# Side rows of the distance matmul in two fp32r halves, silu written back to its bank, GpSimd making all low halves of the expert weights

### Which function is being tuned?

```python
# layer 0, mixture of experts, computed densely for every token
#   all experts' rows lie in 46 tiles of 128 rows (2 tiles shared, 44 routed)
expert_out = vmap(lambda gw, uw, dw: silu(x @ gw.T) * (x @ uw.T) @ dw.T)(Wg, Wu, Wd)
routed = einsum('eth,te->th', expert_out, rw)          # rw: routing weight per token and expert
# layer 1, attention over a causal window of 64 keys, 8 heads of 16
diff = k_windows - q_h[:, :, None, :]
dist = sqrt((diff * diff * m_h).sum(-1) + 1e-8)        # m_h: metric of the head
neg_d, loc = top_k(-dist, 32)
infl = exp(-neg_d_positive); context = sum(infl * v[loc])
```

### What was edited?

Four things change. (1) The side rows of the distance matmul become fp32r: each length of a query or key is stored as a high half and a remainder in separate rows, so that 128 partitions are used in place of 56; ScalarE makes the high halves, VectorE the remainders, and the constant rows are loaded once and written to `La` and `Ra` by ScalarE. (2) On even expert steps silu is written back to its PSUM bank, and VectorE multiplies it there by `Rb` into `S` (which empties the bank) before the product with `U`. (3) GpSimd makes `Wlo` of all 184 steps; VectorE made those of every fourth. (4) The expanded queries of the last batch are all made by GpSimd. The `ORDER` strings are new throughout.

```diff
-SIDE = GT * NH
-AUX = SIDE + NH + TQ
+NEAR = 2 * SIDE
+MASK = NEAR + 2 * NH
...
-        Pk = sb("Pk", [SIDE + NH, PADK + T])
-        La = sb("La", [AUX, NG, 128])
-        Ra = [sb(f"Ra{i}", [AUX, GT, WK]) for i in range(2)]
+        Pk = sb("Pk", [MASK, PADK + T], FR)
+        PQ = sb("PQ", [NEAR, 128], FR)
+        La = sb("La", [128, NG, 128], FR)
+        Ra = [sb(f"Ra{i}", [128, GT, WK], FR) for i in range(2)]
...
-        def split_on_vector(n):
-            return n % 4 == 3
...
         def queries_on_vector(b, g):
-            return g % 2 == 1
+            return g % 2 == 1 and b < B - 1
...
# TensorE: experts, downs, distances
-                        pe.wait_ge("wlo_v" if split_on_vector(n) else "wlo_p", split_count(n))
+                        pe.wait_ge("wlo", n + 1)
...
-                    if weighted(m):
-                        pe.wait_ge("tw_v" if weight_on_vector(m) else "tw_p", weight_count(m))
+                    if weighted(m) and not weight_on_vector(m):
+                        pe.wait_ge("tw_p", weight_count(m))
...
-                    pe.wait_ge(empty(bank("pq", b)), nth("pq", b) + 1)
+                    pe.wait_ge("la", 2 * b + (1 if g < 2 else 2))
...
# VectorE: weights of even steps, lengths
-                        dve.wait_ge(empty(bank("u", n)), nth("u", n) + 1)
-                        tt(s[:, :], s[:, :], Rb[k][:, :], ALU.mult).then_inc(sems("tw_v"), 1)
+                        dve.wait_ge("silu", weight_count(n))
+                        if n >= RING:
+                            dve.wait_ge("down", n - RING + 1)
+                        emptied(tt(s[:, :], Rb[k][:, :], ps("g", n)[:, :], ALU.mult), "g", n)
...
+            def lengths_of_keys(b):
+                yield
+                dve.wait_ge("pk_hi", b + 1)
+                t = filled("nm", b)
+                emptied(stt(Pk[NEAR:, PADK:], Pk[NEAR:, PADK:].bitcast(F), K("negside")[NEAR:MASK, :], t[NEAR:MASK, :],
+                            ALU.mult, ALU.add), "nm", b)
...
-                q = t[0:SIDE, 0:128].rearrange("p (g t) -> p g t", g=NG).unsqueeze(2).to_broadcast([SIDE, NG, NH, TQ])
-                a = tt(La[0:SIDE, :, :].rearrange("p g (h t) -> p g h t", h=NH), q, pick4, ALU.mult)
-                emptied(a, "pq", b)
+                a = emptied(stt(PQ[:, :], PQ[:, :].bitcast(F), K("negside", NEAR), t[0:NEAR, 0:128], ALU.mult, ALU.add),
+                            "pq", b)
...
+                for g in (slice(0, 2), slice(2, NG)):
+                    n = g.stop - g.start
+                    q = PQ[:, :].bitcast(F).rearrange("p (g t) -> p g t", g=NG)[:, g, :].unsqueeze(2)
+                    tt(La[0:NEAR, g, :].rearrange("p g (h t) -> p g h t", h=NH), q.to_broadcast([NEAR, n, NH, TQ]),
+                       pick4[:, g, :, :], ALU.mult).then_inc(sems("la"), 1)
+                    yield
...
# ScalarE: silu, lengths
-                    if n >= RING:
-                        sc_.wait_ge("down", n - RING + 1)
-                    emptied(act(S[n % RING][:, :], t[:, :], ACT.Silu), "g", n)
+                    if weighted(n) and weight_on_vector(n):
+                        act(t[:, :], t[:, :], ACT.Silu).then_inc(sems("silu"), 1)
+                    else:
+                        if n >= RING:
+                            sc_.wait_ge("down", n - RING + 1)
+                        emptied(act(S[n % RING][:, :], t[:, :], ACT.Silu), "g", n)
...
-                a = emptied(act(Pk[SIDE:, PADK:], t[SIDE:SIDE + NH, :], ACT.Copy), "nm", b)
+                act(Pk[NEAR:, PADK:], t[NEAR:MASK, :], ACT.Copy).then_inc(sems("pk_hi"), 1)
+                yield
+                t = filled("pq", b)
+                if b > 0:
+                    sc_.wait_ge("la", 2 * b)
+                act(PQ[:, :], t[0:NEAR, 0:128], ACT.Copy).then_inc(sems("pq_hi"), 1)
...
# GpSimd: splits
             def splits():
                 for n in range(total):
-                    if n < WRING - 1 or not split_on_vector(n):
-                        yield
-                        split(n)
+                    yield
+                    split(n)
```

More of the change, by code:

```diff
@@ L40 @@
     "sp":
-        "vvvvvvvvvvvvvvvvvvvvvvvvvvvvsvvsvsvvvvssvss",
+        "vvvvvvvvvvvvvvvvvvvvvvvvvvvvvsvsvvvvvsvssss",
     "pe":
[L43 to L51, removed]
-    "dve":
[L53 to L60, removed]
@@ L61 @@
-    "act":
[L62 to L68, removed]
+        "yeyeyeeeemaeaemayasasemseeaemmamseeeeemeeeemeemeeemmeeeumeemaeauameeueaueyeeymemeyeememmeemmeeeeeeem"
@@ new lines @@
+        "ememmeeemeeeemmmeeemyeemeemeemeeeeeememmeeesmmsmmeeseeemseemmeeeeememeeyeeeymeeeeyhemmmeemeememmeeee"
+        "ehmeeehmmeeheehmeehheemmhemymhemhaeeeeadeededmmmeeeamameaeeedemeeetdmemeadtedeeeamtmtemedmemeeetemet"
+        "emteeteemmtmeeemeemeemeaeeaetatmemetmmeeteeateemmsmeseesteemseeeteemteetmhmmeeeytymeemymteeeehememmh"
+        "heeemehhemeeememhyeehmmeeheameeehemedeadedeaeeedamadmaetadeeeetmmemmeeemedmmemeeeetemtmmteedtaeemata"
+        "eemeeamtemtseeeemteeeemmtmseteeemteeteeesmmeeemmtmseemeeetmaeteheeaeemmaeeetaeeaemmhtaehameeetmmeehh"
@@ new lines @@
+        "eehhmeheeemmmmhaeeheeeadeeemdememmeemdeemdaeemmdtatdfemeeemeeeemmdtmeemtdeeeeemmeeetemtmtmteeeetemem"
+        "eemetmeteeetmeemeemteeeeemmtmeeeeeeetmmmtmmtfhtftftfhfhfhhffhhffhfhhfdfffddfdtdffttdfdtfdttftftffttt"
+        "tfftfftffttftttt",
+    "dve":
+        "yyyycyyyyyyyyceyyyyyyyyyyayyeycyayyyyyymyeemaeaeyyameaemeaemeeumueuameuuuuueaeumeauemyeyeymyeyyyyyyy"
+        "ymeeyyemeeyyyymeyeyymemeeeyymeeyymeemeeyymeemeemeemeeeemeyyeyyhhyhmheyyeymyyyehhemeyemeyyyyyhyeyomee"
+        "yyhmehehhhymehahhehameeokmeekkkkkamkeemoekkkkemeaokegkkkkkmeagekmakkeegmkegkkekamkeekmekagkemekkemeg"
+        "kkkkekgamekaekygmkekkeyegyemyyegemehhhehmgehhyyeygmyyeyyyyeyymhyyyoeeyymyyyyyeehmehhheyhmehaehhmeehm"
+        "oeakkokkkkaeakkmeaokegkkmekekmeakeamekekagkkgkmekkemkkkeakegakkmegkemeemegkkkkegmekekgmekkekmekgkeke"
+        "eagmeheahhhmeemhheaeagahmeegameoahehhahhmeemehhehhmeeomkeekkkomkkeakagokekmeekkmekekkkkmekemkegekkgm"
+        "ekgkkekkgmeekmekegkkmeegkkkmeekmkkekgemekekmeegkkghhhhghhghfhhhhhhhhhkkkkkkfkkkkkkkkgkkkgkkkkkkgkkkg"
+        "gkkkfkkkkkkkkgggkkkgkgfggg",
@@ new lines @@
+    "act":
+        "xxyxyyxeeccexexxayassesxeyaxseexxexxeeexexxaeexexaauxeuexuuyuexyexxexeexxxeexexexexexxeexxeyxeexxeee"
+        "xexyexexsxsexesexexxexexesxyexeyxemexxeehxxxeeexxehexhxexehxheehhheyhxxxhhexkxenkkexnknkeneaxaxeexnk"
+        "exnkxeenxgkxneangenxxexexxeengexnegexxxeaxxeexaeexaxgexexegxexssexesexxeygemsxxxegexeyyxhexxeexhehhe"
+        "xxexexehxhhheyxxehexxhhkkeeknexnnknxanakxnekkxenaegkexxxenenxexexeagxnexxegeanxanexexgexexesxexegxse"
+        "exgexxxseeexxexsegmxexexexaxegaehxxehaehxexehxhexhhaheexxheahehkkxxknaexekennxenxexxknnengxkkfexekxe"
+        "enngenxxxeexexxexengngeexxxeexxgeexxexexegexexexeegmgfhfhhfhhfhhfhhhhkfnnfkknnnnkkfnnnngkfkngnknnfgn"
+        "nfgfgfgffgg",
@@ L69 @@
     "pool":
[L70 to L73, removed]
+        "lllylllammaalllaallmallamlmlllalmlmlyymlllmllmllmllmlmlyllmllmllmlmllmllmllmlllmllmlyyllmllmlllmllml"
@@ L74 @@
+        "homllmlymhlllllommolmllqalmlolqlmlmaaqallalmplaqlmlmlaqlmlllalmpqllmlqmllmlplqlmlmllllmyylpllmlmholl"
+        "mlylmlhmlllmlolollaqolaammmlqlaamllalalmqmplallqmlqllmlplmlmlqlmlmlllqpmllmqllllmllmallmpaaaallahoml"
+        "mlahallmlolmlmlomlllqolmllmqmqlllmllplmqlmlqlmpllmlllmqllmlqlpmlmmqphoohoooqoqooqpqqpqqqp",
 }
@@ L76 @@
 _at = 0
-for _n, _w in (("ident", 128), ("bd", 128), ("tri", 64), ("neglo", 1), ("ones", 128), ("heads", NH + 128), ("pick", 128),
+for _n, _w in (("ident", 128), ("bd", 128), ("tri", 64), ("neglo", 1), ("ones", 128), ("heads", 2 * NH + GT * NEAR), ("pick", 128), ("negside", 1),
                ("eps8", 1), ("even", 1), ("odd", 1), ("sel", 128), ("quarter", 4)):
@@ L98, in constants @@
     one = (p[:, None] // HD == h[None, :]) * 1.0
-    tiles = np.einsum("ij,ph->pijh", np.eye(GT), one).reshape(128, GT * SIDE)
-    put("heads", np.concatenate([one, tiles], axis=1))
-    put("pick", (np.arange(SIDE)[:, None] % NH == p[None, :] // TQ) * 1.0)
+    tiles = np.einsum("ij,ph->pijh", np.eye(GT), one).reshape(128, GT, 1, SIDE).repeat(2, 2).reshape(128, GT * NEAR)
+    put("heads", np.concatenate([one, one, tiles], axis=1))
+    put("pick", (np.arange(NEAR)[:, None] % NH == p[None, :] // TQ) * 1.0)
+    put("negside", (p[:, None] // SIDE == 1) * -1.0 + ((p[:, None] >= NEAR + NH) & (p[:, None] < MASK)) * -1.0)
     put("sel", (p[:, None] % 16 == p[None, :] // 8) * 1.0)
@@ L109, in extras @@
 def extras():
[L111 to L116, removed]
+    lhs = np.zeros((128, 128), np.float32)
+    rhs = np.zeros((128, GT, WK), np.float32)
+    t, k, p = np.arange(TQ), np.arange(WK), np.arange(128)
+    lhs[NEAR:MASK] = np.arange(2 * NH)[:, None] % NH == p[None, :] // TQ
+    lhs[MASK:MASK + TQ] = t[:, None] == p[None, :] % TQ
+    rhs[0:NEAR] = (np.arange(NEAR)[:, None] % SIDE // NH == np.arange(GT)[None, :])[:, :, None]
```

(97 more changed lines are left out.)

### Where does the old version spend its time?

The page is one execution under the profiler, slowest core; times in us unless marked ns, Lnnn a source line. Parts: engine busy times, 40 slices in busy tenths (PEclk is TensorE's granted clock), DMA queues, the critical chain, the costliest instruction groups (busy, mean ns, idle before and its releaser), DMA issues.

```text
span 737.9 us, 12696 instructions
## 1 busy us (share of the span) xinstructions
PE 667.7 (90%) x3984; PEld 443.9 (60%) x3984; DVE 596.5 (81%) x2527; ACT 414.0 (56%) x759; POOL 367.5 (50%) x406
## 2 busy tenths in 40 slices
PE   3899999999999999999899999999999999889722
PEld 2555676666556666666556676666666566677621
DVE  3888657987986999899938999948759999549983
ACT  2555245467566847466557575454877463478600
POOL 2157255656553766456535955646634666222220
PEclk9999999999999999999998999999999999999955
DMA  9930000000000000000000000000100000010101
GB/s 288 365 95 1 0 1 0 1 0 1 23 12 1 10 11 18 8 13 17 17 1 1 11 13 16 14 6 2 25 9 10 16 13 16 4 42 26 34 19 28
DMA packets 25727, 21.99 MB, mean 30 GB/s; under 512 B 1920, under 2 KB 23596, under 8 KB 25148
## 3 DMA queue, kind: packets, MB, share of 16 engines
q1 hardware_dynamic: 25660, 21.18, 9.6%
HBM read 18.95 MB, written 2.23 MB: 29 GB/s over the span
## 4 chain that ended last, share of the span: by engine, by line
PE 48%; DVE 37%; issue 4%; POOL 4%; ACT 3%; DMA 2%; SPq 1%; DVEq 0%; ACTq 0%; POOLq 0%
PE bank_X L512 13%; PE bank_A L512 12%; PE bank_G L512 11%; PE bank_U L512 10%; DVE S L809 9%; DVE Wk L1233 9%; DVE m L1230 6%; DVE GWk L809 2%; DMA vw<-vscratch 2%; SPq L414 1%; DVE rr L809 1%; POOL S L1550 1%; DVE hg L817 1%; DVE Wlo L809 1%; PE bank_X L521 1%
## 5 line engine op out<-in xcount | busy, mean ns | idle before, releaser
L512 PE MATMUL bank_A<-S,WdT 128*128 128x512 f32 x368 | 188.0, 613 | 2.1 <-POOL S L1550 1.2
L1550 POOL TENSOR_TENSOR Wlo<-Wgu,Whi 128x256 fp32r<-128x256 f32 x138 | 110.1, 804 | 112.9 <-ACT Whi L1293 112.7
L1550 POOL TENSOR_TENSOR S<-S,Rb 128x512 f32<-128x512 f32 x88 | 117.4, 1335 | 94.7 <-DVE S L809 94.3
L809 DVE TENSOR_TENSOR S<-S,bank_U 128x512 f32<-128x512 f32 x184 | 124.0, 679 | 43.4 <-PE bank_U L512 27.2
L1293 ACT ACTIVATE S<-bank_G 128x512 f32<-128x512 f32 x184 | 107.7, 595 | 89.5 <-PE bank_G L512 80.0
L1293 ACT ACTIVATE Whi<-Wgu 128x256 fp32r<-128x256 f32 x184 | 74.9, 414 | 93.4 <-PE bank_U L512 83.2
L512 PE MATMUL bank_U<-xH,Whi 128*128 128x512 f32 x184 | 96.2, 523 | 9.1 <-DVE S L809 8.8
L512 PE MATMUL bank_G<-xH,Whi 128*128 128x512 f32 x184 | 98.3, 534 | 3.9 <-POOL Wlo L1550 2.1
L512 PEld LDWEIGHTS bank_A<-S,WdT 128*128 128x128 f32 x368 | 66.0, 192 | 40.0 <-issue 22.3
L1233 DVE MATCH_REPLACE8 Wk<-m,Wk 128x79 f32<-128x79 f32 x384 | 82.0, 225 | 0.0
L809 DVE TENSOR_TENSOR S<-S,Rb 128x512 f32<-128x512 f32 x88 | 76.6, 874 | 2.2
(11 more groups left out here) (238 smaller groups left out, 1177.8 us busy)
## 6 DMA issues: line engine op xcount, KB each, us to landing
vw<-vscratch SPq DMA_DIRECT2D x32, 158.0 KB
Wgu<-in_Wgu SPq DMA_DIRECT2D x2, 2048.0 KB, 15.1
xs<-in_x SPq DMA_DIRECT2D x4, 256.0 KB, 6.9
wqk<-in_w_qkv SPq DMA_DIRECT2D x1, 1024.0 KB, 7.4
Wgu<-in_Wgu SPq DMA_DIRECT2D x1, 1024.0 KB, 9.0
vscratch<-mo SPq DMA_DIRECT2D x4, 256.0 KB
out<-xs SPq DMA_DIRECT2D x3, 256.0 KB, 3.0
Wgu<-in_Wgu SPq DMA_DIRECT2D x1, 512.0 KB, 5.2
```

The costliest lines, as they stand in the source:

```text
L512: return engine.matmul(dst, lhsT, rhs, start=start, stop=stop)
L809: return engine.tensor_tensor(dst, a, b, op)
L1550: return engine.tensor_tensor(dst, a, b, op)
```

### What were the times without the change?

| what | value |
|---|---|
| median time | 739.52 us |
| profiled execution, time / span | 739.74 / 737.9 us |
| mean granted TensorE clock | 0.962 |
| PE busy | 667.7 us (90%) |
| VectorE (DVE) busy | 596.5 us (81%) |
| ScalarE (ACT) busy | 414.0 us (56%) |
| GpSimd (POOL) busy | 367.5 us (50%) |

### What happened to the run time?

Faster: a run takes 3.8% less time than it did.

| what | before | after |
|---|---|---|
| median time | 738.48 us | 710.51 us |
| ratio, 95% interval | | 0.9617 (0.9557 to 0.9678) |
| profiled execution, time / span | 739.74 / 737.9 us | 710.37 / 708.6 us |
| last down product starts at | 633.8 us | 612.3 us |
| from there to the end of the span | 104.1 us | 96.3 us |

The kernel is 28 us faster; the time before is here the median of four runs. The interval of the ratio is about 4.5 us to either side. The last down product marks the end of the expert steps. The first of these two lines of instructions on the tile `S` (min/median/max ns, first and last start) is of before, the second of after; each is in a fence of its own.

The account below looks back on a forecast made before the run. It took TensorE and VectorE to share the bound in the expert steps (48% and 37% of the chain). Sum: 739.5 - 11 - 9 + 2 = 721.5, told as 722 us, 8 times in 10 between 708 and 736 us.

Parts of the forecast that it names:

- TensorE loses 0.55 us a group, 11 us of 13 count.: Side matmul beside expert steps: one fp32r record for two float32 ones saves 0.55 us times 24, about 13 us, 11 counted.
- VectorE's work falls by a net 38 us, of which a quarter counts, 9 us.: Expert steps: VectorE sheds low halves (25.1 us) and weighting time (17.2 us), gains about 4 us; 9 us reach the end.
- The quarter: Share of VectorE's net 38 us saving in the expert steps forecast to reach the end, 9 us, TensorE being nearly full.
- GpSimd takes the 46 low halves, 37 us, into its free time.: Expert steps: GpSimd makes 46 more low halves at 804 ns, 37 us, in its free time.
- The end grows by 2 us.: Last batch alone at the end: lengths pass one more operation on ScalarE and VectorE each, about 2 us more.
- GpSimd's order and held gate banks stall TensorE.: Expert steps, strongest way to slower: TensorE stalls about 0.15 us in each of 184 steps, about 745 us; slower 0.08.

### Why the prediction held in its direction and missed in its terms

The prediction was 722 us in a range of 708 to 736; 710.51 us was measured, 28 us gained where 18 were forecast. The main cause of the measured outcome is work taken from VectorE (21.0 us by its two parts), and next to it work taken from TensorE (12.8 us by its two). Each part was measured by undoing it alone in the changed kernel: silu to `S` again costs 12.2 us, every fourth low half on VectorE 8.8 us, the side matmul in float32 6.7 us, the last queries on VectorE about 4 us. Padding the side rows to 128 partitions in the kernel before gains 6.1 us. Each loss is good to about 5 us and the padding's gain to about 2, and together they exceed the 28 us, so they rank the causes and do not add up to the gain.

**"TensorE loses 0.55 us a group, 11 us of 13 count."** The saving was mis-sized, and its sum came out nearly right by luck, by errors that cancel. It counted 24 groups, and the trace has 32, eight of them behind the last expert step. The float32 side matmul over 56 partitions cost TensorE more than its own 0.80 us: its weight loads did not overlap the matmuls around it. From the matmul before it to the end of those behind it the group went from 2.17 to 1.38 us at the places read, 0.79 us less, 25 us if all 32 groups are like these (an estimate; TensorE's busy time fell by 27.4 us). About half of that reached the end: 6.1 us for the partitions (0.40 us a group) and 6.7 us for the three passes less (0.39 us a group), 13 us together.
**"VectorE's work falls by a net 38 us, of which a quarter counts, 9 us."** This is the step that failed. The mechanism was right (the weighting fell to 680 ns, as told), and so was the work: the records of the two savings add up to 42 us less and those of the new operations to about 6 us more. VectorE's busy time, which counts overlapping records once, fell by 29 us. The share that reaches the end was wrong: silu in the bank and the low halves on GpSimd cost 21 us when undone singly, more than twice the forecast, though such single losses need not add. The quarter was given only the reason that TensorE is nearly full beside it; the chain had put 37% of the span on VectorE. Undone, the low halves pass on a third of their 27.3 us, the weightings 12.2 us for 21.0 us more of VectorE.

The weighting is worth more than its mean says, for two reasons. The extra comes in lumps: 28 of the 88 weightings of the kernel before had no GpSimd work beside them and took 688 ns, the others 961 ns in the mean and up to 2,843 ns, and such a lump stops every later piece in VectorE's fixed order. And GpSimd loses too: with silu back in `S` its low halves take 825 ns in the mean, in the change 749 ns. Keeping the change's order of weighting and product but reading `S` from SBUF took 726.75 us, 17.9 us more than the change by the ratios, so it is the operand in the bank and not the earlier place. The prediction had read 874 against 679 ns as a matter of bank or no bank and had not asked why.

The Trainium skill ("SBUF — State Buffer", Who interferes with whom) gives the rule behind this: a VectorE instruction with two SBUF inputs contends with a GpSimd instruction that reads SBUF, and one with at most one SBUF input, outside its 2-port modes, doesn't. The traces agree: the products with `U` beside GpSimd work took at most 690 ns, the weightings up to 2,843 ns. The same page says that issue order decides who blocks. One place of the record does not look like that: a weighting that starts at 141.03 us, while a GpSimd operation runs until 141.12 us, ends at 143.62 us, past two more GpSimd operations that start behind it, at 141.08 and 142.34 us, and have their usual length. The times are when records start; who issued first they do not show.

**"GpSimd takes the 46 low halves, 37 us, into its free time."** Right as to the free time; its busy time grew by only 18 us in all, since a low half took 749 ns in the mean in place of 804 ns and other operations got shorter too.

**"The end grows by 2 us."** Wrong in sign: from the last down product to the end it is 7.8 us less. The step missed that the four expanded queries moved off VectorE lie in the unbroken row of top-32 rounds; undone alone in the changed kernel they lengthened this stretch from 96.3 to 100.8 us, 0.69 us of work each, behind 1.7 to 1.9 us of waiting in three of the four (in the kernel before the same four had no such wait). Eight side matmuls lie there too: with them in float32 again the stretch took 98.9 us, and padding their rows in the kernel before took it from 104.1 to 103.1 us. These three, 4.5, 2.6 and 1.0 us, are together about the 7.8 us. What limits the stretch changed as well: of its length the chain that ended last spent 17.5% on the MATCH_REPLACE8 line of the top-32 rounds before, 13.2% with the four queries on VectorE again and 1.7% in the change, and on the loads of the value windows 11.3%, 11.1% and 25.7%. So with the queries gone the rounds no longer end it. Each is one profiled execution, and the granted clock of the stretch was 0.83 before and 0.89 in the change; what of the gain the clock accounts for was not separated.

**"GpSimd's order and held gate banks stall TensorE."** The way to a slower time did not come about: of TensorE's waits those for `Wlo` add up to 1.9 us in the change, 2.1 us before, and those of the gate banks for VectorE to 1.7 us, none before. (The prediction's 0.15 us in each of 184 steps is 27.6 us, which on its sum of 721.5 gives 749 us and not 745.)

```profile
PE bank_G L505 <- POOL Wlo L1571: 1.9, 2, 1.4
```

```profile
PE bank_G L505 <- DVE S L802: 1.7, 3, 1.1
```

**The new order.** It is no cause by itself. The same work (all but the silu part) took 724.7 us in the old order and 723.5 us in the new, which the intervals of about 4 us do not tell apart; what the silu part gains was measured in the new order alone. With all four parts undone the new order took 751.2 us, 11 us above the kernel before. That is more than the single losses add up to (39 us against 32), and that kernel keeps the 128 partitions, which gained 6.1 us in the old order. Why the old work suits the new order so ill stays open; the few operations that make the halves and the places that I chose for the 46 low halves are in that number.

### What carries over to other kernels?

On VectorE, look at the spread of an operation's durations and not at its mean: where the same shape takes 0.69 us alone and up to 2.8 us beside GpSimd, put one of its inputs in a PSUM bank, as here, where both engines gained. When two engines share the bound in a fixed order, take the share that a saving passes on from the chain and not from the busy digits: here about half of TensorE's and a third to a little over half of VectorE's saved time reached the end. In a stretch where one engine works without a pause, an operation that waits there can cost more than its own time: here four queries of 0.69 us, 2.8 us together, lengthened the stretch by 4.5 us.

### What did the runs show of the hardware?

A float32 matmul over fewer than all partitions can cost more than one over 128: the 316-column side matmul took 0.73 us, from its start to the next one's, over 56 partitions and 0.53 us over 128, and its weight loads had 0.37 us of idle time before them at the place shown, where those over 128 ran ahead. Zero rows alone gained 6.1 us of 738.5. Whether it is the count of rows or another trait of the 56-row operand was not separated. The Trainium skill ("TensorE: Matmul & The Clock Gate", LDWEIGHTS) says that a weight load's time goes by its columns and not by its rows. The load's own record agrees (among the expert steps 184 ns in the mean over 56 partitions, 188 to 189 ns over 128). The matmul of the side rows and the eight behind it took 0.40 us less over 128 partitions, and that goes with when the loads start: at the places read the first load started 0.01 us ahead of its matmul over 56 partitions and 0.23 us over 128.

GpSimd can pass VectorE twice in a row: a weighting with both inputs in SBUF took 2.59 us in place of 0.69 us, past two GpSimd operations of 1.29 and 0.73 us that started 0.05 and 1.31 us after it; a third GpSimd operation was running when it started. This is one place of the trace. The same VectorE operation with one input in a bank took at most 690 ns beside GpSimd work.
